# A gated cross-attention and FFN layer: the order of the first row, and where the FFN weights are rounded

## The chip, the cores and the metric

The kernel runs on one core of one Trainium2 chip. The metric is the device time of one execution in microseconds (us). The kernel before took 860.69 us (median of 3 runs, 860.03 to 862.69). A difference of under 0.3% can hardly be told from no change here.

A core has TensorE (PE: matmuls and transposes; PEld is its weight load), VectorE (DVE), ScalarE (ACT), GpSimd (POOL) and SyncE (SP, which here only issues DMAs). They run side by side and meet at semaphores. DMAs are issued by an engine's queue and carried by 16 shared DMA engines.

## The reference, cut to what matters

Sixteen batch rows, each with x of 256x256 and a context of 77x256, all float32:

```
y   = layernorm(x)                       # no weights
lat = layernorm(y)*w + b ; med = layernorm(ctx)*w' + b'
q   = lat @ Wq ; k, v = split(concat(lat, med) @ Wkv)     # 333 keys, 8 heads of 64
x1  = x + tanh(g_xattn) * (softmax(q k^T * 8) v) @ Wo
h   = gelu(lin(layernorm(x1), W_fc, b_fc, A_fc, B_fc))    # 256 -> 1024
out = x1 + tanh(g_ffn) * lin(h, W_proj, b_proj, A_proj, B_proj)
lin(x, W, b, A, B) = x @ fq(W)^T + b + 2 * (x @ A^T) @ B^T
fq(W): scale = max|W| / 127 ; w + (clip(round(w/scale), -128, 127) * scale - w)
```

The rounding of W needs the largest absolute value of the whole weight before its first element can be done.

## The kernel before, in words

All matmuls work on values split in two parts, a rounded high part (`hi`, written by ACT) and the rest (`lo`, written by DVE), in three passes (hi·hi, hi·lo, lo·hi; `three_pass`).

The order of the work is written out by hand. The constant STEPS is 16: one row of attention is 16 steps, each of one head and one tile of 128 queries. In a step PE makes scores of 128x333 in PSUM; DVE takes the negated row maximum (`neg_max`, L648); ACT takes the exponential and its sum (L744); DVE inverts the sum and scales (`probs`, L658 and L660); PE transposes the probabilities (L836) in the next step; ACT and DVE split them (L768, L587); every second step PE multiplies with v (L849) and ACT and DVE split the output of a head. DVE's order in a step is: `neg_max`, the splits of the step before, the scaling, and then its part of the fills. PE's order in a step is: scores, fills, transposes of the step before, values.

The fills are the other work, listed step by step in `FILL` (L53): for the row before the one in attention its output projection (`WO`), layer norm and transposition (`YT`) and first FFN layer (`FC`), for the row before that its second FFN layer (`PJ`), and for the row to come its layer norm (`LN`, by DVE and POOL), transposition and affine (`XT`, `XS`) and projections: four 128-wide tiles of k (`K` 0 to 3), two groups of q (`Q` 0 and 1, four heads each), three tiles of v (`V` 0 to 2). Each engine walks through the same list in order and does its own part of each item. I call the rows of attention 0 to 15, and s0 to s15 the steps of one.

Before row 0 there is one long list, `FIRST_FILL` (L74): LN, the splits of the projection weights (`SP` 0 for k, 1 for q, 2 for v), XT, XS and all nine projections of row 0. k and q go through staging tiles to the layout that the scores want, by DMAs between places of SBUF that SP issues in its own order: `lay_out_k(g)` is 4 DMAs, `lay_out_q(g)` 8, each g for four heads. Tiles K 2, K 3 and Q 1 use the same staging tiles as K 0, K 1 and Q 0, so PE waits for the first layouts (`wait_for_k(0)`, `wait_for_q(0)`) before it computes them.

The FFN weights are prepared in the fills of row 0 (`FFN_WEIGHTS`, L79). `SP` 3 splits Wo (it needs the tanh of the gates, and these come over `partition_broadcast` on POOL). `AM` 0 and 1 take the largest absolute value of each weight per partition on DVE (L680, 128x2048 each), after `AM` 1 POOL reduces over the partitions (`partition_all_reduce`, L539), and `QS` makes scale and inverse on DVE (L603, L605). `QZ` rounds a piece of 512 columns, eight pieces in all: three instructions of DVE (times inverse plus a large constant; clip on both sides; minus the constant times scale: L595 to L599), then two of POOL (minus w, plus w: L512, L514), through two buffers `quant`. `LT` transposes the LoRA B factors (DVE, L689). `FW` 0 to 7 transpose the rounded weights on PE, add the LoRA product (L960 to L968) and split the bank into the final w1 (0 to 3) and w2 (4 to 7) on ACT (L764) and DVE (L563, L694).

Of the kernel before, what the change touches and what calls it, by code (L numbers as in the profile page):

```python
# [73 lines left out]
FIRST_FILL = [("LN", 1), ("SP", 1, 0), ("SP", 1, 1), ("XT", 1), ("XS", 1), ("SP", 1, 2), ("K", 1, 0),  # L74
              ("K", 1, 1), ("Q", 1, 0), ("V", 1, 0), ("V", 1, 1), ("K", 1, 2), ("K", 1, 3), ("Q", 1, 1), ("V", 1, 2)]
# [3 lines left out]
FFN_WEIGHTS = [  # L79
    [("SP", 0, 3), ("AM", 0, 0)],  # L80
    [("AM", 0, 1), ("LT", 0, 0)],
    [("LT", 0, 1), ("QS", 0), ("QZ", 0, 0, 0)],
    [("LT", 0, 2), ("QZ", 0, 0, 1)],
    [("QZ", 0, 0, 2)],
    [("FW", 0, 0), ("QZ", 0, 0, 3)],
    [("FW", 0, 1), ("QZ", 0, 1, 0)],
    [("FW", 0, 2), ("QZ", 0, 1, 2)],
    [("FW", 0, 3), ("QZ", 0, 1, 1)],
    [("QZ", 0, 1, 3)],
# [56 lines left out]
def steps_of(b):  # L146

    if b == -1:
        return [FIRST_FILL]
    steps = [fill + extra for fill, extra in zip(FILL, FFN_WEIGHTS)] if b == 0 else FILL  # L150
    steps = [[i for i in fill if 0 <= b + i[1] < B] for fill in steps]
# [13 lines left out]
def gated_layer_kernel(nc, x, ctx_in, g_x, g_f, lat_w, lat_b, med_w, med_b, wq, wkv, wo,  # L165
                       w_fc, b_fc, a_fc, bb_fc, w_pj, b_pj, a_pj, bb_pj, out):
    stack = ExitStack()
    with stack:
# [22 lines left out]
        minus_half = sb("minus_half", [P, 3])  # L191
        affine_w = sb("affine_w", [P, 2, DT])
# [9 lines left out]
        qinv = sb("qinv", [P, 2])  # L202

# [59 lines left out]
        quant = [overlay(f"quant{a}", [P, 512], yt_place + 2048 * a)[:, :] for a in range(2)]  # L263
# [19 lines left out]
        quant_rounded, quant_ready = sem("quant_rounded"), sem("quant_ready")  # L283
# [90 lines left out]
        def _(sp):  # L374
# [28 lines left out]
            def lay_out_q(g):  # L403

                for odd, rows in enumerate(halves):
                    heads = slice(4 * g + odd, 4 * g + odd + 3, 2)
                    for half in halves:
                        for part in range(2):
                            sp.dma_start(q_full[half, part, heads, :].bitcast(F32),
                                         q_stage[rows, part, :, :].bitcast(F32)).then_inc(q_laid_out[g], 16)  # L410

            def iteration(b):
                parity = b % 2
                if 1 <= b < B:
                    staged()
                    lay_out_k(1)
                    lay_out_q(1)
                if b >= 2:
                    store(b - 2, 0)
                if b == -1:  # L420
# [45 lines left out]
        def _(pool):  # L466
# [6 lines left out]
            nc.gpsimd.memset(ident[:, :], 0.0).then_inc(pool_self, 1)  # L473
            nc.gpsimd.memset(minus_half[:, :], -0.5).then_inc(consts_ready, 1)
# [32 lines left out]
            def quantised(j, c):  # L507

                n = QUANT_ORDER.index((j, c))
                pool.wait_ge(quant_rounded, n + 1)  # L510
                w, q = (wfc_flat, wpj_flat)[j][:, c * 512:(c + 1) * 512], quant[n % 2]
                nc.gpsimd.tensor_tensor(q, q, w, ALU.subtract).then_inc(pool_self, 1)  # L512
                pool.wait_ge(*own())
                nc.gpsimd.tensor_tensor(w, q, w, ALU.add).then_inc(quant_ready, 1)  # L514

            def iteration(b):
                parity = b % 2
                for fill in PLAN[b]:
                    for name, rel, args, k in fill:
                        if name == "LN":  # L520
                            layer_norm()
                        elif name == "WO":
# [18 lines left out]
                        elif name == "QZ":  # L541
                            quantised(*args)
# [5 lines left out]
        def _(dve):  # L548
# [40 lines left out]
            def quantise(j, c):  # L589

                n = QUANT_ORDER.index((j, c))
                w, q = (wfc_flat, wpj_flat)[j][:, c * 512:(c + 1) * 512], quant[n % 2]
                if n >= 2:
                    dve.wait_ge(quant_ready, n - 1)
                nc.vector.tensor_scalar(q, w, qinv[:, j:j + 1], ROUND, ALU.mult, ALU.add).then_inc(vector_self, 1)  # L595
                dve.wait_ge(*own())
                nc.vector.tensor_scalar(q, q, ROUND + QMAX, ROUND - QMAX - 1.0, ALU.min, ALU.max).then_inc(vector_self, 1)
                dve.wait_ge(*own())
                nc.vector.tensor_scalar(q, q, ROUND, qscale[:, j:j + 1], ALU.subtract, ALU.mult).then_inc(quant_rounded, 1)  # L599

            def quantisation_scale():
# [38 lines left out]
            def iteration(b):  # L640
                parity = b % 2
                for s, fill in enumerate(PLAN[b]):
# [19 lines left out]
                    for name, rel, args, k in fill:  # L662
# [21 lines left out]
                        elif name == "QZ":  # L684
                            quantise(*args)
# [333 lines left out]
```

## Time and profile before

| What | Value |
|---|---|
| median of 3 runs | 860.69 us (860.03 to 862.69) |
| the profiled execution's own time | 858.31 us |
| its span in the profile | 856.5 us |
| mean granted TensorE clock | 0.962 of full speed |
| busy: PE, DVE, ACT, POOL | 758.8, 625.0, 564.9, 263.8 us |
| `neg_max` of s0 of row 0, of row 1, of row 2 starts at | 33.15, 108.77, 157.10 us |

Busy time adds up an engine's instructions; matmuls overlap, so a busy PE is not PE at its peak. A timeline row gives start, duration, engine, line, operation, what is written and read, and in brackets how long the engine sat idle before and what ended that ("issue" is idle time to which the profile gives no cause).

### The profile page before, as it was taken

To read this page: it belongs to the slowest core of one execution; us is meant where nothing else is said; L and a number is where in the kernel's file an instruction comes from. 1 tells how busy PE (TensorE), PEld (TensorE's weight loads), DVE (VectorE), ACT (ScalarE), POOL (GpSimd) and SP (SyncE) were. 2 spreads that over 40 slices of the span, in tenths; PEclk is the share of its full clock that TensorE was granted. 3 is DMA by queue.
4 is the path that set the end of the run, shared out by engine and by line. 5 is a ranking of instruction groups with operands and counts; after the bars stand their busy time and mean duration, and the time that the engine had idled before them with its cause. 6 is when DMAs were issued, how large, how long until landed. Compare 5 with 4: busy or idle time off the path is not lost.

```text
span 856.5 us, 15301 instructions
## 1 busy us (share of the span) xinstructions
PE 758.8 (89%) x5378; PEld 688.9 (80%) x5378; DVE 625.0 (73%) x1715; ACT 564.9 (66%) x1437; POOL 263.8 (31%) x426
## 2 busy tenths in 40 slices
PE   4519989999999999998999999999999999999776
PEld 3416878888988888887988888888888888889676
DVE  4567976959687786958697786959596886869550
ACT  4214668676776867686776767686776768677631
POOL 2035233241413333241413333331513233331423
PEclk9855989999999999999999999999999999999998
DMA  7700433415242434325142434325152334334000
GB/s 229 170 0 1 110 82 84 116 46 145 53 105 68 110 88 116 90 61 143 40 109 66 108 89 116 90 68 137 39 130 61 92 88 116 88 84 106 20 7 19
DMA packets 76259, 74.67 MB, mean 87 GB/s; under 512 B 10917, under 2 KB 75142, under 8 KB 76182
## 3 DMA queue, kind: packets, MB, share of 16 engines
q1 hardware_dynamic: 76182, 73.69, 33.9%
q8 instruction: 43, 0.70, 0.3%
q14 instruction: 34, 0.28, 0.1%
HBM read 14.02 MB, written 4.19 MB: 21 GB/s over the span
## 4 chain that ended last, share of the span: by engine, by line
DVE 44%; PE 27%; ACT 17%; issue 6%; POOL 2%; SPq 2%; DMA 1%; POOLq 0%; ACTq 0%; DVEq 0%
DVE neg_max L648 9%; DVE probs L660 8%; ACT probs L744 7%; PE g_ps L804 6%; PE g_ps L806 6%; PE g_ps L805 6%; DVE pt_lo L587 6%; DVE ot_lo L587 5%; DVE inv_sums L658 3%; DVE v L563 3%; ACT xt L730 3%; ACT L744 2%; PE g_ps L849 2%; DVE q_stage L563 2%; PE sp_ps L836 2%
## 5 line engine op out<-in xcount | busy, mean ns | idle before, releaser
L744 ACT ACTIVATE probs<-sp_ps,neg_max 128x333 f32<-128x333 f32 x256 | 138.4, 541 | 187.6 <-DVE neg_max L648 185.2
L648 DVE TENSOR_REDUCE neg_max<-sp_ps 128x1 f32<-128x333 f32 x256 | 126.1, 493 | 72.5 <-PE sp_ps L829 71.1
L836 PE MATMUL sp_ps<-ident,probs 128*128 128x128 f32 (+1 forms) x768 | 134.8, 285 | 36.0 <-DVE probs L660 33.6
L836 PEld LDWEIGHTS sp_ps<-ident,probs 128*128 128x128 f32 (+1 forms) x768 | 90.3, 145 | 72.5 <-DVE probs L660 64.7
L768 ACT ACTIVATE pt_hi<-sp_ps 128x384 fp32r<-128x384 f32 x256 | 124.7, 487 | 31.3 <-PE sp_ps L836 31.3
L587 DVE TENSOR_TENSOR pt_lo<-sp_ps,pt_hi 128x384 fp32r<-128x384 f32 x256 | 140.1, 547 | 0.6 <-ACT pt_hi L768 0.6
L829 PE MATMUL sp_ps<-k_full,q_full 128*128 128x334 f32 x512 | 134.0, 344 | 0.0
L660 DVE TENSOR_SCALAR probs<-probs,inv_sums 128x333 f32<-128x333 f32 x256 | 109.4, 427 | 9.0
L849 PE MATMUL g_ps<-pt_hi,v 128*128 128x256 f32 (+1 forms) x384 | 109.4, 314 | 0.0
L849 PE MATMUL g_ps<-pt_lo,v 128*128 128x256 f32 (+1 forms) x384 | 98.7, 284 | 0.0
L482 POOL TENSOR_SCALAR neg_mean<-moments 128x3 f32<-128x3 f32 x16 | 3.1, 195 | 289.0 <-DVE moments L616 289.0
L530 POOL TENSOR_TENSOR h_lo<-h,h_hi 128x512 fp32r<-128x512 f32 x64 | 82.2, 1284 | 5.1
L829 PEld LDWEIGHTS sp_ps<-k_full,q_full 128*128 128x128 f32 x512 | 80.7, 196 | 0.1
L528 POOL CAST h_hi<-h 128x512 fp32r<-128x512 f32 x64 | 39.2, 613 | 133.5 <-ACT h L751 133.5
L658 DVE RECIPROCAL inv_sums<-sums 128x1 f32<-128x1 f32 x256 | 41.1, 161 | 53.0 <-ACT probs L744 51.0
L804 PE MATMUL g_ps<-w_hi,h_hi 128*128 128x256 f32 x256 | 75.4, 295 | 4.5 <-POOL h_lo L530 4.5
L804 PE MATMUL g_ps<-yt_hi,w_hi 128*128 128x256 f32 x256 | 74.1, 289 | 3.2 <-DVE yt_lo L563 3.0
L849 PEld LDWEIGHTS g_ps<-pt_lo,v 128*128 128x128 f32 (+1 forms) x384 | 74.6, 194 | 0.0
L849 PEld LDWEIGHTS g_ps<-pt_hi,v 128*128 128x128 f32 (+1 forms) x384 | 73.8, 192 | 0.0
L806 PE MATMUL g_ps<-w_hi,h_lo 128*128 128x256 f32 x256 | 73.0, 285 | 0.0
L805 PE MATMUL g_ps<-w_lo,h_hi 128*128 128x256 f32 x256 | 72.9, 285 | 0.0
L806 PE MATMUL g_ps<-yt_hi,w_lo 128*128 128x256 f32 x256 | 72.4, 283 | 0.0
(127 smaller groups left out, 2010.1 us busy)
## 6 DMA issues: line engine op xcount, KB each, us to landing
q_full<-q_stage SPq DMA_DIRECT2D x256, 128.0 KB, 2.8
k_full<-k_stage SPq DMA_DIRECT2D x128, 167.0 KB, 3.0
x_in<-in_x SPq DMA_DIRECT2D x16, 256.0 KB
rows<-in_x SPq DMA_DIRECT2D x16, 256.0 KB, 3.3
out<-rows SPq DMA_DIRECT2D x32, 128.0 KB, 2.3
c_in<-in_ctx SPq DMA_DIRECT2D x16, 77.0 KB
rows<-in_L_xattn_Wkv SPq DMA_DIRECT2D x2, 512.0 KB, 5.3
wfc_in<-in_L_ffn_W_fc SPq DMA_DIRECT2D x1, 1024.0 KB, 8.8
```

What stands on the lines that cost most here:

```text
L530: nc.gpsimd.tensor_tensor(h_hl[1][:, two, :], h[:, two, :], h_hl[0][:, two, :].bitcast(F32), ALU.subtract).then_inc(h_split, 1)
L587: nc.vector.tensor_tensor(lo, source, hi.bitcast(F32), ALU.subtract).then_inc(split_sem, 1)
L648: nc.vector.tensor_reduce(neg_max[:, s % 4:s % 4 + 1], sp_ps[n % SHARED][:, 0:KEYS], AX.X, ALU.max, negate=True).then_inc(max_ready, 1)
L660: nc.vector.tensor_scalar(probs[s % 2][:, :], probs[s % 2][:, :], inv_sums[:, s:s + 1], None, ALU.mult).then_inc(p_ready, 1)
L744: nc.scalar.activation(probs[s % 2][:, :], sp_ps[n % SHARED][:, 0:KEYS], ACT.Exp, bias=neg_max[:, s % 4:s % 4 + 1], accum_out=sums[:, s:s ...
L768: nc.scalar.activation(hi, source, ACT.Copy).then_inc(pt_hi_ready, 1)
L804: nc.tensor.matmul(target, sh, mh, start=start, stop=False)
L805: nc.tensor.matmul(target, sh, ml, start=False, stop=False)
L806: return nc.tensor.matmul(target, sl, mh, start=False, stop=stop)
L829: last = nc.tensor.matmul(sp_ps[n % SHARED][:, 0:KP], q_full[:, part, head, t * P:(t + 1) * P], k_full[:, head, :], start=part == 0, stop= ...
L836: last = nc.tensor.transpose(sp_ps[n % SHARED][0:KROWS[c], c * P:(c + 1) * P], probs[n % 2][:, c * P:c * P + KROWS[c]], ident[:, :])
L849: last = nc.tensor.matmul(g_ps[k][:, 0:N], stationary, pt_hl[head % 2][part][0:KROWS[c], c, :], start=c == 0 and part == 0, stop=c == KT - ...
```

## The change

- `FIRST_FILL` is cut to K 0, K 1, Q 0 and the three V tiles. `SP` 1 comes after XS, `SP` 2 between K 0 and K 1. Both `AM` and `SP` 3 are moved into it (AM 0 after Q 0, AM 1 after V 0, SP 3 last).
- Row 0 gets a list of its own: K 2 in s0; K 3, Q 1 and QS in s1; the rounding in s2 to s6; LT in s3 to s5; FW 0 to 3 in s6 to s9. FW 4 to 7 go to s0 to s3 of row 1.
- The first layout of q is divided: SP issues the four DMAs of the even heads, ACT, after V 0, the four of the odd heads. SP lays out K 2, K 3 and Q 1 at the start of row 0. PE waits for the first layouts at the first scores, and for the second ones at s8, in every row.
- The rounding: ACT multiplies a piece of 1024 columns with the inverse scale and adds the large constant (`QR`, four pieces, in place), POOL clips it above and subtracts the constant (`QZ`, one instruction a piece, in place). The lower clip, the scale, and the minus w, plus w are gone, and so are the buffers `quant`. The scale (times the gate for w2) goes into the copies of FW: ACT's factor is `wscale`, and DVE's split is a `scalar_tensor_tensor` for all eight. LT multiplies with the inverse scale too, and QS makes `wscale` with two more small instructions.

```diff
-FIRST_FILL = [("LN", 1), ("SP", 1, 0), ("SP", 1, 1), ("XT", 1), ("XS", 1), ("SP", 1, 2), ("K", 1, 0),
-              ("K", 1, 1), ("Q", 1, 0), ("V", 1, 0), ("V", 1, 1), ("K", 1, 2), ("K", 1, 3), ("Q", 1, 1), ("V", 1, 2)]
+FIRST_FILL = [("LN", 1), ("SP", 1, 0), ("XT", 1), ("XS", 1), ("SP", 1, 1), ("K", 1, 0), ("SP", 1, 2), ("K", 1, 1), ("Q", 1, 0), ("AM", 1, 0), ("V", 1, 0), ("AM", 1, 1), ("V", 1, 1), ("V", 1, 2), ("SP", 1, 3)]
...
+FIRST_ROW = [
+    [("K", 0, 2)],
+    [("K", 0, 3), ("Q", 0, 1), ("QS", 0)],
+    [("QR", 0, 0, 0)],
+    [("QZ", 0, 0, 0), ("QR", 0, 0, 1), ("LT", 0, 0)],
+    [("QZ", 0, 0, 1), ("QR", 0, 1, 0), ("LT", 0, 1)],
+    [("QZ", 0, 1, 0), ("QR", 0, 1, 1), ("LT", 0, 2)],
+    [("QZ", 0, 1, 1), ("FW", 0, 0)],
+    [("FW", 0, 1)],
+    [("FW", 0, 2)],
+    [("FW", 0, 3)],
...
+SECOND_ROW = [
     [("FW", 0, 4)],
     [("FW", 0, 5)],
     [("FW", 0, 6)],
     [("FW", 0, 7)],
...
@@ SP, before row 0
-                    for g in range(2):
-                        staged()
-                        lay_out_k(g)
-                        staged()
-                        lay_out_q(g)
+                    staged()
+                    lay_out_k(0)
+                    staged()
+                    lay_out_q(0, (0,))
@@ POOL
-                nc.gpsimd.tensor_tensor(q, q, w, ALU.subtract).then_inc(pool_self, 1)
-                pool.wait_ge(*own())
-                nc.gpsimd.tensor_tensor(w, q, w, ALU.add).then_inc(quant_ready, 1)
+                nc.gpsimd.tensor_scalar(w, w, ROUND + QMAX, ROUND, ALU.min, ALU.subtract).then_inc(quant_ready, 1)
@@ DVE
-                nc.vector.tensor_scalar(q, w, qinv[:, j:j + 1], ROUND, ALU.mult, ALU.add).then_inc(vector_self, 1)
...
-                nc.vector.tensor_scalar(q, q, ROUND + QMAX, ROUND - QMAX - 1.0, ALU.min, ALU.max).then_inc(vector_self, 1)
...
-                nc.vector.tensor_scalar(q, q, ROUND, qscale[:, j:j + 1], ALU.subtract, ALU.mult).then_inc(quant_rounded, 1)
...
+                nc.vector.tensor_copy(wscale[:, 0:1], qscale[:, 0:1])
+                nc.vector.tensor_tensor(wscale[:, 1:2], qscale[:, 1:2], gates[:, 1:2], ALU.mult).then_inc(scale_ready, 1)
@@ ACT
+            def lay_out_first_q():
+                act.wait_ge(stage_ready, 2)
+                for half in halves:
+                    for part in range(2):
+                        act.dma_start(q_full[half, part, 1:4:2, :].bitcast(F32),
+                                      q_stage[halves[1], part, :, :].bitcast(F32)).then_inc(q_laid_out[0], 16)
...
+                            nc.scalar.activation(w, w, ACT.Identity, scale=qinv[:, j:j + 1],
+                                                 bias=round_up[:, :]).then_inc(quant_rounded, 1)
```

## Rows read from the trace of the kernel before

**Rows 1.** Windows: busy us (count) of PE, PEld, DVE, ACT, POOL; granted clock; DMA

```profile
66.00:82.00 16.00, 16.00 (x50) 10.73 (x50) 12.08 (x27) 7.67 (x19) 7.30 (x7) 0.50 0.00 1
113.00:119.00 6.00, 5.33 (x24) 4.60 (x23) 5.30 (x17) 3.40 (x10) 3.13 (x7) 0.50 0.85 199
160.00:210.00 50.00, 47.25 (x351) 43.41 (x350) 39.08 (x115) 34.93 (x90) 15.32 (x27) 1.00 0.39 97
```

**Rows 2.** Timeline of PE: start us, us, engine, line, operation

```profile
31.72 0.76 PE L829 MATMUL sp_ps<-k_full,q_full 128*128 128x334 f32 x4
...
64.58 1.09 PE L960 MATMUL g_ps<-ident,wfc_in 128*128 128x128 f32 x4 [5.97 <-POOL wfc_in L514]
```

**Rows 3.** Timeline of SP's queue

```profile
21.36 5.20 SPq L409 DMA_DIRECT2D q_full<-q_stage  x8
```

**Rows 4.** Timeline of DVE, 33 to 53 us

```profile
33.15 0.49 DVE L648 TENSOR_REDUCE neg_max<-sp_ps 128x1 f32<-128x333 f32 x1
...
35.61 1.28 DVE L580 SCALAR_TENSOR_TENSOR wo_lo<-h,gates,wo_hi 128x1024 fp32r<-128x1024 f32 x1 [0.42 <-ACT wo_hi L721]
36.82 2.28 DVE L680 TENSOR_REDUCE amax<-wfc_in 128x1 f32<-128x2048 f32 x1
...
41.22 0.75 DVE L611 BATCH_NORM_STATS2 stats<-x_in 128x6 f32<-128x256 f32 x2 [0.42 <-DMA c_in<-in_ctx]
...
44.73 0.67 DVE L689 TENSOR_SCALAR rows<-g_ps 16x512 f32<-16x512 f32 x1
...
52.24 0.17 DVE L603 TENSOR_SCALAR qscale<-amax_all 128x2 f32<-128x2 f32 x1 [4.55 <-POOL amax_all L539]
```

**Rows 5.** Timeline of POOL, 8 to 60 us

```profile
17.22 0.55 POOL L534 PARTITION_BROADCAST bpj<-bpj_in  x1 [8.41 <-issue]
...
42.74 0.20 POOL L482 TENSOR_SCALAR neg_mean<-moments 128x3 f32<-128x3 f32 x1 [24.83 <-DVE moments L616]
...
51.83 0.37 POOL L539 PARTITION_ALL_REDUCE amax_all<-amax  x1 [5.64 <-issue]
59.23 1.25 POOL L512 TENSOR_TENSOR quant<-quant,wfc_in 128x512 f32<-128x512 f32 x1 [7.02 <-issue]
```

**Rows 6.** Timeline of ACT: a split of 1024 columns

```profile
12.99 1.04 ACT L721 ACTIVATE wkv_hi<-rows 128x1024 fp32r<-128x1024 f32 x1
```

**Rows 7.** Groups of POOL's instructions: busy us, mean ns, idle before

```profile
L528 POOL CAST h_hi<-h 128x512 fp32r<-128x512 f32 x64 | 39.2, 613 | 133.5 <-ACT h L751 133.5
...
L489 POOL TENSOR_SCALAR xn<-x_in,neg_mean,rstd 128x256 f32<-128x256 f32 x32 | 17.6, 556 | 1.7
```

**Rows 8.** Timeline of POOL, then of DVE, at 78 us

```profile
78.24 1.27 POOL L514 TENSOR_TENSOR wpj_in<-quant,wpj_in 128x512 f32<-128x512 f32 x1
...
78.39 1.32 DVE L660 TENSOR_SCALAR probs<-probs,inv_sums 128x333 f32<-128x333 f32 x1
```

**Rows 9.** Timeline of PE, row 0: scores of s6, s8, s9; an FW's last part

```profile
68.15 0.91 PE L829 MATMUL sp_ps<-k_full,q_full 128*128 128x334 f32 x2
...
79.03 0.91 PE L829 MATMUL sp_ps<-k_full,q_full 128*128 128x334 f32 x2
...
85.32 0.47 PE L829 MATMUL sp_ps<-k_full,q_full 128*128 128x334 f32 x2
...
89.62 1.13 PE L968 MATMUL g_ps<-rows,h 16*128 16x256 f32 x4
```

**Rows 10.** Timeline of DVE: `neg_max` of rows 1 to 3

```profile
108.77 0.49 DVE L648 TENSOR_REDUCE neg_max<-sp_ps 128x1 f32<-128x333 f32 x1
...
110.47 0.49 DVE L648 TENSOR_REDUCE neg_max<-sp_ps 128x1 f32<-128x333 f32 x1
...
117.34 0.50 DVE L648 TENSOR_REDUCE neg_max<-sp_ps 128x1 f32<-128x333 f32 x1
...
190.62 0.49 DVE L648 TENSOR_REDUCE neg_max<-sp_ps 128x1 f32<-128x333 f32 x1
...
204.81 0.49 DVE L648 TENSOR_REDUCE neg_max<-sp_ps 128x1 f32<-128x333 f32 x1
```

More of the change, by code:

```diff
@@ L95 @@
     [],
+    [],
+    [],
+    [],
+    [],
+    [],
+    [],
+    [],
+    [],
+    [],
+    [],
 ]
-QUANT_ORDER = [(i[2], i[3]) for step in FFN_WEIGHTS for i in step if i[0] == "QZ"]
+QUANT_ORDER = [(i[2], i[3]) for step in FIRST_ROW for i in step if i[0] == "QR"]
 TAKES = {"XT": DT, "FC": 1, "WO": 1, "YT": 1, "Q": 1, "K": 1, "V": 1, "LT": 1, "FW": 1, "O": 1}
@@ L149, in steps_of @@
         return [FIRST_FILL]
-    steps = [fill + extra for fill, extra in zip(FILL, FFN_WEIGHTS)] if b == 0 else FILL
-    steps = [[i for i in fill if 0 <= b + i[1] < B] for fill in steps]
+    extras = {0: FIRST_ROW, 1: SECOND_ROW}.get(b, [[]] * STEPS)
+    steps = [[i for i in fill if 0 <= b + i[1] < B] + extra for fill, extra in zip(FILL, extras)]
     for s, fill in enumerate(steps):
@@ L202, in gated_layer_kernel @@
         qinv = sb("qinv", [P, 2])
+        wscale = sb("wscale", [P, 2])
         x_in = sb("x_in", [P, RT, D])
@@ L401, in lay_out_k, with lay_out_q @@
                                      k_stage[rows, part, :, :].bitcast(F32)).then_inc(k_laid_out[g], 16)
-            def lay_out_q(g):
-                for odd, rows in enumerate(halves):
+            def lay_out_q(g, odds=(0, 1)):
+                for odd in odds:
                     heads = slice(4 * g + odd, 4 * g + odd + 3, 2)
@@ L409, in lay_out_q @@
                             sp.dma_start(q_full[half, part, heads, :].bitcast(F32),
-                                         q_stage[rows, part, :, :].bitcast(F32)).then_inc(q_laid_out[g], 16)
+                                         q_stage[halves[odd], part, :, :].bitcast(F32)).then_inc(q_laid_out[g], 16)
             def iteration(b):
                 parity = b % 2
-                if 1 <= b < B:
+                if 0 <= b < B:
                     staged()
                     lay_out_k(1)
+                    if b == 0:
+                        staged()
                     lay_out_q(1)
@@ L473, in _ @@
             nc.gpsimd.memset(ident[:, :], 0.0).then_inc(pool_self, 1)
+            nc.gpsimd.memset(round_up[:, :], ROUND)
             nc.gpsimd.memset(minus_half[:, :], -0.5).then_inc(consts_ready, 1)
@@ L521, in iteration @@
                             layer_norm()
+                        elif name == "QZ":
+                            quantise(*args)
                         elif name == "WO":
@@ L762, in iteration @@
                             act.wait_ge(g_to_scalar, tok.due(g_to_scalar))
-                            gate = gates[:, 1:2] if name == "FW" and args[0] >= 4 else 1.0
-                            nc.scalar.activation(hi, source, ACT.Copy, scale=gate).then_inc(hi_ready, 1)
+                            factor = wscale[:, args[0] // 4:args[0] // 4 + 1] if name == "FW" else 1.0
+                            nc.scalar.activation(hi, source, ACT.Copy, scale=factor).then_inc(hi_ready, 1)
+                            if b == -1 and name == "V" and args[0] == 0:
+                                lay_out_first_q()
                     if transposes:
@@ L819, in wait_for_q, with scores @@
                 pe.wait_ge(q_laid_out[g], tok.due(q_laid_out[g], 16 * 8))
-            def scores(n, last_row):
+            def scores(n):
                 head, t = divmod(n % STEPS, RT)
+                if n == 0:
+                    wait_for_k(0)
+                    wait_for_q(0)
                 if n % STEPS == STEPS // 2:
-                    if last_row:
-                        wait_for_k(1)
+                    wait_for_k(1)
                     wait_for_q(1)
@@ L870, in fill_item @@
                         pe.wait_ge(xt_split, tok.due(xt_split))
-                        if row >= 0:
-                            wait_for_k(1)
-                    if name == "K" and args[0] == 2:
+                    if name == "K" and args[0] == 2 and rel == 1:
                         wait_for_k(0)
-                    if name == "Q" and args[0] == 1:
+                    if name == "Q" and args[0] == 1 and rel == 1:
                         wait_for_q(0)
@@ L981, in iteration @@
                     if run_scores:
-                        scores(n, b == B - 1)
+                        scores(n)
                     for item in fill:
```

70 lines of the change are left out of this document (32 added, 38 removed).

## The prediction

> **What bounds the kernel now.** I read the windows first. In steady rows PE is busy 47.25 of 50 us at the full granted clock, 1.00 [rows 1]: from row 1 on PE is the bound, and one row takes about 47.7 us (`neg_max` of s0 at 157.10, in the table of times, and at 204.81 [rows 10]). The change leaves that part alone. The start is different: `neg_max` of s0 of row 0 starts at 33.15 [rows 4], that of row 1 at 108.77 [rows 10], so row 0 takes 75.6 us, 28 more than a steady one. The timelines say why. Before s0 stand all nine projections and both layouts; the scores start at 31.72 [rows 2]. In s0 DVE has the split of Wo and the first maximum, 1.28 and 2.28 us [rows 4]. Then DVE idles 4.55 us for POOL's reduction over partitions [rows 4], which itself starts 5.64 us after POOL's last work, and the first rounding starts after 7.02 more [rows 5]; PE idles 5.97 for the rounded weights [rows 2]. From then the clock stays at 0.50 (1.2 GHz) from 66 to 82 with PE busy in all of it [rows 1].
>
> **The start.** The list before row 0 loses K 2, K 3 and Q 1 and the waits on the layouts, and gets both maxima and the split of Wo. Two chains race. (a) The layout: q's 8 DMAs issued from 21.36 for 5.20 us [rows 3] ended in PE's next use of the staging tile at 28.8 (the last issue at about 25.9 and 2.9 to land). Half of them now go out from ACT, in parallel, but ACT gets to them only after V 0, so I expect the last landing between 26.3 and 28.5, and scores then. (b) DVE: Q 0's split ends at about 19.6 (0.7 earlier than before, since SP 1 and SP 2 no longer stand before K 0); then maximum 2.28, V 0's split 0.67, maximum 2.28: 24.8. POOL reduces (0.37 [rows 5]) and broadcasts (0.55 and about 0.3): 26.1. ACT makes tanh and Wo's high part (0.2 and about 1.1 by [rows 6]): 27.4; DVE's split 1.28: 28.7. Both end near 28.8, so s0 starts there: 33.15 - 28.8 = 4.3 us gained. Bounds: 3.3 (ACT's four DMA issues hold V 1 and V 2 up by a microsecond more) to 5.5.
>
> This needs POOL's "issue" time before the reduction to be hidden. It shows three times after a change between ordinary and cross-partition instructions (8.41, 5.64, 7.02), and not at 42.74, where the layer norm starts 0.1 us after its moments though a broadcast was POOL's last work [rows 5]: there the cost lay under a wait of 24.83 us. So I take it to begin when POOL's earlier work ends, at 8.8, long before the maxima at 24.8. The switch back falls into 26 to 34, before the second layer norm needs POOL at about 34.7.
>
> **Row 0.** (1) s0 to s5. A step of attention alone takes 1.70 us (108.77 to 110.47 [rows 10]): 6 x 1.70 = 10.2. DVE's own work in them: two splits of k at about 0.5, one of q at 0.67, the layer norm 1.4 (three operations from 41.22 [rows 4]), QS about 0.75 (four small ones at 0.17 [rows 4] and their waits), LT 0.6 twice and 0.4: 5.8. ACT's four QR, each 1.04 by [rows 6], come before the copy of the transposed probabilities for which DVE waits; mostly they run while DVE scales and splits, so of 4.2 us I let 1.1 show. Bounds 0 and 4.2. (2) POOL's QZ: 1024 columns, not in the trace. From the cast of 512 in 0.613 and the scaling of 256 in 0.556 [rows 7] it is 1.2 to 2.2 us; I take 1.9, nearer to the second, a tensor_scalar too. Four of them are 7.6 us of POOL where 16 instructions of 1.3 were, and FW 0 needs but the first. What they cost is DVE time: at 78.39 `probs` took 1.32 instead of 0.40, and ended with POOL's instruction that had begun at 78.24 [rows 8]. Per QZ at most 2.0 us; I take 0.7 for all four, as `probs` of the same step starts before QZ does. Bounds 0 and 8. s0 to s5 are thus 10.2 + 5.8 + 1.1 + 0.7 = 17.8 us. (3) s6 to s8 have XT and FW, FW, and K, K and FW, just what s6 to s8 had: PE's own row of work, at the low clock, takes 68.15 to 85.32 = 17.2 us [rows 9]. The rounding of DVE that stood beside it goes, but PE was the later one. (4) s9 has Q and FW 3 at the full clock: Q about 1.45, FW 1.6 (the last part 1.13 [rows 9], the transposes 0.5), scores and transposes 0.6: 3.6. (5) s10 to s15 are now as in a steady row: 190.62 to 204.81 = 14.2 [rows 10]. Row 0: 17.8 + 17.2 + 3.6 + 14.2 = 52.8 us instead of 75.6: 22.8 gained.
>
> The Trainium skill, SBUF — State Buffer, in its part on the shared port pair, says that a DVE instruction in a two-port mode and a GpSimd instruction exclude each other for a whole instruction, whichever starts first. The trace agrees: the stall above ended with POOL's instruction. If each QZ met one `probs` right at its start, the sum would be 7 us smaller by that rule.
>
> **What row 1 pays.** FW 4 to 7 move into s0 to s3, which took 117.34 - 108.77 = 8.6 us [rows 10]. s0 becomes PE's 0.3 + 1.6 + 0.3 + 0.7 = 2.9, s1 (with the layer norm) 3.6. For s2 and s3 the clock decides. It was 0.50 from 113 to 119 already [rows 1], after row 0's last projections, with attention alone; and FW with attention did not lift it in 66 to 82 [rows 1]. So I take 0.50 for s2 and s3: by [rows 9], s6 to s8 without their XT and K, about 5.0 and 4.1. Sum 15.6: 7.0 us lost. At the full clock s2 and s3 would be 2.9 each, and the slow WO step behind them 1.2 shorter: 1.9 lost in all, the other bound.
>
> The other edits cost nothing that counts: `wscale` in the copies replaces a constant, the memset of the constant runs at the start of POOL, and the second layouts (from about 35 to 46) are due at s8 at 55.
>
> **Sum.** 4.3 + 22.8 - 7.0 = 20.1 us. Made against the profiled execution, 858.3 gives 838.2; the median stands 2.4 higher, so 840.6 us for the median.
>
> **The rivals.**
> (A) The clock stays up in row 1: 5.1 more gained, 835.5. For it: the clock was back by 85.32, where scores take 0.47 instead of 0.91 [rows 9], and stayed through FW 4 to 7 behind it. Against: there K, Q and V stood beside them. Chance 0.27.
> (B) POOL's issue time begins at the wait and isn't hidden. The reduction then starts 5.6 us after the second maximum, DVE gets to s0 at 34.3, and start and sum lose 5.5: 846. For it: 5.64 and 7.02 alike stand in front of a first use. Against: 42.74 [rows 5]. Chance 0.15. The trace shows 5.64 in front of it, and no run here shows on which side of a wait it falls when the wait is the longer one.
> (C) Row 0's first steps are worse than summed: QZ blocks `probs` in each of four steps (up to 7 more) and QR shows in full (3 more). At half of that, 845.6. For it: the stall at 78.39. Against: QR and QZ follow the exponential, and `probs` too. Chance 0.13.
> (D) The other side: the clock does not come back. With PE busy 47.25 of 50 us in steady rows [rows 1], a row at 1.2 GHz takes some 40 us more. From half a row on the gain is gone; a whole row gives about 880. It decides in row 1, between FW 7 and the first-layer matmuls of s8. For it: 16 us of busy PE at 0.50 [rows 1]. Against: WO's matmuls brought it back after 119, and every later row has them. Chance 0.03.
> (E) The early start does nothing, as the layouts or Wo's split end at the old 33: then the gain is 16, 845. It is no change in sign. Chance 0.04.
>
> **How the numbers follow.** The forecast has 0.38, its own range 836 to 844. 832 to 848 takes in A, B, C and E and the bounds of QR and QZ but for their far ends. All but D, and a little of unforeseen loss, are faster by more than 0.3% (2.6 us, about what a measurement here can tell from no change): faster 0.95, same 0.02, slower 0.03.
>
> **What would show it.** `neg_max` of s0 at 28 to 29.5; POOL's reduction within half a microsecond of the second maximum (B: 5.6 later). `neg_max` of s0 of row 1 near 81.6, of row 2 near 137. QZ of 1.2 to 2.2 us and `probs` instructions over 0.5 us beside them (C). No wait of PE on POOL for the weights. The clock at 0.50 between s2 of row 1 and WO (right) or 1.00 (A). Steady rows still 47.7 us; if they are not, the forecast is wrong as a whole.

## The result, and the profile after

The changed kernel took 829.49 us (median of 4 runs, 828.34 to 831.86), the kernel before 860.36 beside it: ratio 0.964, 95% interval 0.9612 to 0.9669. That is 30.9 us faster; the forecast was 20.1, and 829.5 lies under the low end of the range, 832. Profiled executions: 829.06 us with a span of 827.3, against 858.31 with 856.5.

First the line of the page with the granted clock in 40 slices of 20.7 us.

```profile
span 827.3 us, 15268 instructions
PEclk9889999999999999999999999999999999999887
```

The clock is low in two places only, the first 50 us and the last 50. Three rows of DVE's timeline give the account: `neg_max` of s0 of rows 0, 1 and 2.

```profile
30.00 0.50 DVE L658 TENSOR_REDUCE neg_max<-sp_ps 128x1 f32<-128x333 f32 x1 [1.53 <-PE sp_ps L860]
...
75.69 0.49 DVE L658 TENSOR_REDUCE neg_max<-sp_ps 128x1 f32<-128x333 f32 x1
...
125.04 0.49 DVE L658 TENSOR_REDUCE neg_max<-sp_ps 128x1 f32<-128x333 f32 x1
```

| Term (us gained) | forecast | measured |
|---|---|---|
| start: 33.15 [rows 4] to 30.00 | 4.3 | 3.2 |
| row 0: 75.6 to 45.7 | 22.8 | 29.9 |
| row 1: 48.3 to 49.35 | -7.0 | -1.0 |
| rows 2 to 15 and the tail: 699.4 to 702.2 | 0 | -2.8 |
| sum (the difference of the spans is 29.2) | 20.1 | 29.3 |

Row 0 by its parts, each the distance between `neg_max` starts: s0 to s5 16.5 (forecast 17.8), s6 to s9 15.0 (20.8), s10 to s15 14.2 (14.2). Row 1: s0 to s3 11.3 (15.6), and s4 2.8 where it was 4.18. The steady rows are 47.69 as before. So the surplus lies in two places, s6 to s9 of row 0 (5.8) and s0 to s4 of row 1 (5.7 with the slow WO step), and in both the forecast had put the clock at 0.50. The windows show what it did; columns as in [rows 1].

```profile
40.00:43.50 3.50, 2.77 (x15) 2.46 (x13) 3.20 (x9) 3.29 (x7) 3.50 (x2) 0.53 1.01 228
43.50:47.00 3.50, 3.43 (x17) 2.87 (x15) 3.25 (x8) 3.46 (x8) 3.50 (x1) 0.50 0.49 106
47.00:51.00 4.00, 4.00 (x23) 2.57 (x21) 1.66 (x4) 3.49 (x10) 4.00 (x3) 1.00 0.00 2
53.50:64.00 10.50, 10.50 (x65) 8.21 (x64) 9.27 (x25) 7.66 (x21) 1.33 (x1) 1.00 0.43 104
```

Apart from 26.6 to 33.4 us, at the start of attention, it was low from 40.2 to 47.0, came back 0.4 us after FW 0 began in s6 (46.62), and stayed at 1.00 until 777.5. Before, it had been low from 24.0 to 27.5, from 37.7 to 82.1 and again from 112.8 to 119.6 [rows 1].

The start, on PE, SP, ACT and DVE:

```profile
29.07 0.90 PE L860 MATMUL sp_ps<-k_full,q_full 128*128 128x334 f32 x2 [6.42 <-DMA q_full<-q_stage]
...
21.33 4.18 SPq L428 DMA_DIRECT2D q_full<-q_stage  x4
...
19.92 4.15 ACTq L740 DMA_DIRECT2D q_full<-q_stage  x4
...
27.18 1.28 DVE L599 SCALAR_TENSOR_TENSOR wo_lo<-h,gates,wo_hi 128x1024 fp32r<-128x1024 f32 x1 [0.83 <-ACT wo_hi L731]
```

DVE was ready at 28.46, as summed (28.7). But PE's first scores waited for q until 29.07. Four DMAs on each of two queues took 4.18 and 4.15 us to issue, 1.04 each in the mean, where eight on SP alone took 5.20, or 0.65 each [rows 3]. So issuing was slower while both did it, and little was won by the division. `neg_max` itself came 0.93 us after the scores began.

POOL and ACT in the preparation of the weights:

```profile
24.75 0.37 POOL L560 PARTITION_ALL_REDUCE amax_all<-amax  x1 [15.94 <-DVE amax L690]
...
35.79 0.20 POOL L503 TENSOR_SCALAR neg_mean<-moments 128x3 f32<-128x3 f32 x1 [10.06 <-DVE moments L626]
...
39.59 7.49 POOL L533 TENSOR_SCALAR wfc_in<-wfc_in 128x1024 f32<-128x1024 f32 x2 [0.17 <-ACT wfc_in L785]
47.05 7.78 POOL L533 TENSOR_SCALAR wpj_in<-wpj_in 128x1024 f32<-128x1024 f32 x2
...
38.27 1.23 ACT L785 ACTIVATE wfc_in<-wfc_in,round_up,qinv 128x1024 f32<-128x1024 f32 x1
...
42.98 0.49 DVE L670 TENSOR_SCALAR probs<-probs,inv_sums 128x333 f32<-128x333 f32 x1
```

The reduction begins 0.14 us after the second maximum ends (22.34 + 2.27 = 24.61): the 5.64 us that stood in front of it [rows 5] are gone under the wait of 15.94. So are the 7.02, and rival B is out. A QZ takes 3.8 us in the mean (3.75 for the first pair, 3.89 for the second), twice what I took (1.9) and above my bound of 2.2; a QR 1.23 (1.04). And still `probs` beside a QZ takes 0.40, 0.49 at most: rival C's stall is not there either.

### The profile page after: what moved, and what is told of

Read it like the earlier page. It is cut to its first block, busy times and chain, and to the rows that moved or that the text cites. A ratio compares the mean times of both kernels' runs of the same rounds, so it can differ in the third digit from the quotient of the medians.

```text
span 827.3 us, 15268 instructions
## 1 busy us (share of the span) xinstructions
PE 749.3 (91%) x5378; PEld 684.8 (83%) x5378; DVE 612.0 (74%) x1693; ACT 568.8 (69%) x1441; POOL 258.4 (31%) x415
## 4 chain that ended last, share of the span: by engine, by line
DVE 44%; PE 24%; ACT 17%; issue 5%; SPq 2%; DMA 1%; POOL 1%; POOLq 0%; ACTq 0%; DVEq 0%
DVE neg_max L658 9%; DVE probs L670 8%; ACT probs L763 7%; PE g_ps L833 6%; DVE pt_lo L606 6%; PE g_ps L835 6%; PE g_ps L834 5%; DVE ot_lo L606 4%; DVE inv_sums L668 3%; DVE v L582 3%; ACT xt L749 3%; ACT L763 2%; PE g_ps L880 2%; DVE q_stage L582 2%; ACT h L770 2%
## 5 line engine op out<-in xcount | busy, mean ns | idle before, releaser
L867 PE MATMUL sp_ps<-ident,probs 128*128 128x128 f32 (+1 forms) x768 | 133.0, 282 | 17.8 <-DVE probs L670 16.2
L797 ACT ACTIVATE pt_hi<-sp_ps 128x384 fp32r<-128x384 f32 x256 | 124.6, 487 | 27.6 <-PE sp_ps L867 27.5
L551 POOL TENSOR_TENSOR h_lo<-h,h_hi 128x512 fp32r<-128x512 f32 x64 | 82.2, 1284 | 5.1
```

The source lines that it names most:

```text
L551: nc.gpsimd.tensor_tensor(h_hl[1][:, two, :], h[:, two, :], h_hl[0][:, two, :].bitcast(F32), ALU.subtract).then_inc(h_split, 1)
L797: nc.scalar.activation(hi, source, ACT.Copy).then_inc(pt_hi_ready, 1)
L867: last = nc.tensor.transpose(sp_ps[n % SHARED][0:KROWS[c], c * P:(c + 1) * P], probs[n % 2][:, c * P:c * P + KROWS[c]], ident[:, :])
```

## The experiments

I call the runs e1 to e6, c1, c2, d1, d2, f1 and f2, as marked below. Times are medians beside runs of the kernel before on the same chip (862.79 us for e1 to e4, 862.41 for e5, e6, c1 and c2, 861.26 for d1, d2, f1 and f2), so runs of different groups are compared by their ratios. Where a row or step begins is read from one trace of each; the trace of the kernel before is its 858.31 us execution.

**The two halves of the change.** Only the start (e1): the new `FIRST_FILL`, layouts and AM/SP 3 before row 0; the old rounding, with FW 0 to 7 in row 0.

```diff
-    [("QZ", 0, 0, 0), ("QR", 0, 0, 1), ("LT", 0, 0)],
+    [("LT", 0, 1), ("QS", 0), ("QZ", 0, 0, 0)],
...
+                nc.vector.tensor_scalar(q, q, ROUND + QMAX, ROUND - QMAX - 1.0, ALU.min, ALU.max).then_inc(vector_self, 1)
```

> The kernel before with only the start of the change: the short list before row 0 (both maxima and the split of Wo in it), K 2, K 3 and Q 1 in s0 and s1, the layout of q divided between SP and ACT. The rounding stays in eight pieces of five instructions. Theory T (the gain is made of stalls taken away, and of TensorE's clock, which comes back earlier when PE has no long gap before the first FW): the start at 30.0 and the reduction off the path are here too, so most of the 30.9 us should be here; but DVE rounds (about 1.4 us a step in eight steps) and POOL needs two instructions a piece, so PE still waits a little for the weights and the clock returns late: 840 to 846. Rival R (the gain lies mostly in the rounding taken off DVE): 850 or more.

Measured: 844.22 us, ratio 0.9792 (0.9769 to 0.9816), as T expected. Row 2 begins at 141.88, 15.2 earlier than before.

Only the rounding (e2): the old order before row 0, the new QR/QZ and the scale in the copies.

```diff
-    [("K", 0, 3), ("Q", 0, 1), ("QS", 0)],
-    [("QR", 0, 0, 0)],
+    [("AM", 0, 1)],
+    [("QS", 0), ("QR", 0, 0, 0)],
```

> The other half: before's start (all nine projections first, maxima in s0 and s1), the new rounding (four pieces, ACT and POOL, scale in the copies), FW 0 to 3 in s6 to s9, FW 4 to 7 in s10 to s13. T: POOL's 5.6 us before the reduction and 7 us after it stay on the path, DVE loses 8 x 1.4 = 11 us of rounding and PE's gap before FW 0 stays over 5 us, so the clock stays at 0.50 through s6 and s7: 847 to 852. R: 840 or less, as most of the 30.9 us is here.

Measured: 854.07 us, 0.9887 (0.9861 to 0.9913), 2 us above T's range. Row 2 begins at 152.21, 4.9 earlier. s6 to s9 of row 0 took 7.84, 4.25, 6.04 and 4.30 = 22.4 us, no less than before (6.42, 4.98, 5.22, 4.11 = 20.7), with the clock at 0.50 from 61.5 to 75.1; 3.13 of the 22.4 are a wait of PE for the weights.

Both, but FW 4 to 7 left in s10 to s13 of row 0 (e3):

```diff
-SECOND_ROW = [
-    [("FW", 0, 4)],
...
+SECOND_ROW = [[] for _ in range(16)]
```

> The changed kernel with FW 4 to 7 back in s10 to s13 of row 0, nothing else. T (FW counts as work for the clock when it stands beside attention at 2.4 GHz): without FW the clock falls in row 1 as it did before (0.50 around s2 to s4, s4 about 4.2 us instead of 2.8); row 0 grows by about 3.5 us, row 1 shrinks by 2.7 less 1.4: 829.5 + 2.2 = 831.7. Rival, the step of my forecast (FW in row 1 drops the clock, attention alone does not): the clock stays at 1.00 in row 1 here and the kernel is at 829 or less.

Measured: 831.63 us, 0.9638 (0.9617 to 0.9659). Row 2 begins at 128.51, 28.6 earlier than before. In these traces the halves alone give 15.2 + 4.9 = 20.1, and 8.5 us come only when both are made. Of these, 6.7 lie in s6 to s9 of row 0, where before, e1, e2 and e3 took 20.7, 20.0, 22.4 and 15.0. Another 2.9 lie in row 1 (48.3, 49.1, 49.1 and 47.0 us), mostly because e1 and e2 each had a second fall of the clock there, late in the row; that may be how the falls happened to lie. The ratios show less: the halves take off 0.0208 and 0.0113 and both 0.0362, which leaves 0.0041, 3.5 us, with an uncertainty about as large. So that something comes only together is shown step by step in s6 to s9; its size in the whole is not.

FW 4 to 7 cost 6.0 us in s10 to s13 (3.78, 4.29, 3.31, 3.80 against 2.29, 2.69, 2.11, 2.11), not the 3.5 expected, and moving them brings row 2 forward by 3.5 us in the traces. In the time of the whole that does not show: 0.9638 here, 0.964 for the changed kernel (though e4 below, with FW in row 1 and one more edit, took 4.0 us less than e3 on the same chip). The clock did fall in row 1 here, where the forecast had it, but from 85.2 to 88.7 only, and s4 took 2.90, not 4.2. So T's total came out with terms that did not.

**The order of the layouts.** All of q's first layout on SP (e4):

```diff
-                    lay_out_q(0, (0,))
+                    lay_out_q(0)
...
-                            if b == -1 and name == "V" and args[0] == 0:
-                                lay_out_first_q()
```

> The changed kernel with all eight DMAs of the first layout of q on SP again, none on ACT. Theory D (the 16 DMA engines are the bound there, 0.90 to 1.06 busy from 20 to 28 us): scores of s0 start within 0.5 us of the 28.99 of the changed kernel, same time, 829.5. Rival I (the issue time of the queue is the bound): the last issue moves from 24.5 to 26 and scores start 1 to 2 us later, 831.

Measured: 827.59 us, 0.9591 (0.9569 to 0.9612). PE and SP:

```profile
28.85 0.90 PE L858 MATMUL sp_ps<-k_full,q_full 128*128 128x334 f32 x2 [5.21 <-DMA q_full<-q_stage]
...
21.33 5.21 SPq L428 DMA_DIRECT2D q_full<-q_stage  x8
```

The scores start 0.22 earlier than with two queues, as Theory D has it, but the time is not the same: 0.9591 against 0.964, about 4 us, with intervals that just touch. The traces show 0.35 of it at row 2, most in s6 of row 0 (5.09 us instead of 5.40). The division to ACT gained nothing and may have cost something.

Then, still all on SP, the scores of s0 wait for the even heads alone (c1):

```diff
-                    wait_for_q(0)
+                    pe.wait_ge(q_laid_out[0], tok.due(q_laid_out[0], 16 * 4))
...
+                    if name == "Q" and args[0] == 1 and rel == 0:
+                        pe.wait_ge(q_odd, 16 * 4)
```

> A better start: the first layout of q all on SP, the even heads' four DMAs first, and PE waits before s0 for these four alone, for the odd heads' only before Q 1. T: the even heads land at about 26.5, so the scores of s0 no longer wait for q and DVE's own list (free at 28.4) sets neg_max of s0: 28.5 instead of 30.0, 828.0. Rival: the transfers share the DMA engines, so the even heads land hardly earlier than all eight, and nothing changes: 829.5.

Measured: 826.74 us, 0.9609 (0.9559 to 0.9658). The scores did start at 26.44, but `neg_max` of s0 only at 29.75, not 28.5: now DVE's own list ended last, at 29.8, as the split of Q 0 on DVE had ended at 20.98 instead of 19.62. This end lies anywhere from 19.6 to 21.0 in the traces of kernels that are the same up to there, so a difference of a microsecond between two starts is no effect of an edit by itself.

And with the split of Wo (`SP` 3) moved from `FIRST_FILL` into s0 as well (c2):

```diff
-    [("K", 0, 2)],
+    [("K", 0, 2), ("SP", 0, 3)],
```

> The same, with the split of Wo moved from the list before row 0 into s0. T: DVE is free at 26.0 and the first scores are there at 26.5, so neg_max of s0 starts at about 27; s0 grows by the 1.6 us of DVE less its own waits of 1.1: another 0.9 us, 827. Rival: s0 grows by all that the start gains (ACT's 1.15 us stand in front of K 2's copy): as c1.

Measured: 827.63 us, 0.9594 (0.956 to 0.9627). `neg_max` of s0 began at 27.34, but s0 took 4.62 instead of 2.12, and row 2 began at 124.32 against 124.16: DVE's 1.28 us and ACT's 1.15 are paid in either place. To settle whether the early even heads gain anything, the changed kernel (f1) and c1's version (f2) ran on one chip:

> The changed kernel again, on the same chip as the next one: 829.5 us, 0.964 of before.

> The changed kernel with all of q's first layout on SP and the scores of s0 waiting for the even heads alone (the odd ones are waited for at Q 1 in s1), again, beside the changed kernel on one chip. Its row 2 began 0.9 us earlier than that of the changed kernel, and its last part kept the full clock for longer. If both last: 826.5 to 828, 1.5 to 3 us faster than the changed kernel. If it was the chip: within 1 us of it.

Measured: changed kernel 830.69 us (829.11 to 831.82, 4 runs), 0.9636 (0.961 to 0.9663); even heads first 827.06 (825.02 to 830.50, 6 runs), 0.9597 (0.9571 to 0.9624). 3.6 us between the medians, though the intervals overlap. Row 2 begins at 126.57 and 123.41. Of these 3.2 us, 1.2 is the start (`neg_max` at 30.19 and 29.00), and 1.35 a fall of the clock in the first (97.5 to 100.9, s8 and s9 of row 1 took 8.11 and 4.51 instead of 7.49 and 3.78), which the changed kernel's first trace does not have. I count 1 to 2 us as this version's own, against the changed kernel. But f2 differs from it in two things, and the one queue alone (e4) stands at 0.9591, with c2 at 0.9594 and this version at 0.9597 and 0.9609: what the early even heads add to the one queue is not shown, and which of these is the fastest can't be told.

**Were the weights late, would the clock stay low?** Three more clips by POOL in front of the first QZ (e5):

```diff
+                if QUANT_ORDER.index((j, c)) == 0:
+                    for _ in range(3):
+                        nc.gpsimd.tensor_scalar(w, w, ROUND + QMAX, 0.0, ALU.min, ALU.subtract).then_inc(pool_self, 1)
+                        pool.wait_ge(*own())
```

> The changed kernel with three more instructions of POOL of the same kind and size before the first piece's own (they clip again what is to be clipped and subtract zero), so that the first rounded weights come 3 x 3.75 = 11 us later, at about 54.6 instead of 43.3, and PE waits some 7 us in s6 before FW 0. Theory T (a long gap of PE takes the clock to 0.50, and FW beside attention does not bring it back before the next projections): the kernel loses the wait and then s6 and s7 at the low clock too, 7 + 3 to 5 us: 839 to 842. Rival (the clock at FW does not depend on the gap): it loses the wait alone, 836 or less, with the clock at 1.00 in s7.

Measured: 840.82 us, 0.9743 (0.9709 to 0.9778), within T's range; by the ratios it is 8.9 us over the changed kernel. PE:

```profile
55.18 1.08 PE L993 MATMUL g_ps<-ident,wfc_in 128*128 128x128 f32 x4 [9.38 <-POOL wfc_in L537]
56.20 2.07 PE L996 MATMUL g_ps<-rows,h 16*128 16x512 f32 x2
...
61.72 1.19 PE L996 MATMUL g_ps<-rows,h 16*128 16x512 f32 x2
```

Row 2 begins 11.4 us later than in the changed kernel, 9.4 of which are this wait. The clock, 0.50 from 48.2, was back at 61.9 (the product of FW 1 took 1.19 instead of 2.07), 6.7 us after PE had work again, and not after 17 as before [rows 2, 9]. So T's time was right and its clock only for s6: s7 took 3.36 us, against 2.74 in the changed kernel. The gap does put FW 0 at 0.50 for its first 6.7 us, which the changed kernel had only for 0.4. But a gap in PE's work alone does not explain a low clock of 44 us.

**What kept the clock down before, and what it cost.** Two experiments on the kernel before. 20 idle-filling matmuls in front of FW 0's wait (d1):

```diff
+                    if n == 0:
+                        for _ in range(20):
+                            nc.tensor.matmul(g_ps[k][:, 0:KP], wkv_hl[0][:, 0, 0:P], xt_hl[0][:, 0, 0:KP], start=True, stop=True)
                     pe.wait_ge(quant_ready, ffn_banks[n][2])
```

> The kernel before, with 20 matmuls of 128 rows and 334 columns (results thrown away) on TensorE in front of FW 0's wait for the rounded weights, where it sat idle for 5.97 us. Open is what kept the clock at 0.50 from 66 to 82 us. Theory I (the idle stretches ahead of FW 0 held it down): the clock is back at 1.00 by about 66 us and stays, the scores of s6 to s9 lie 11 to 13 us apart instead of 17.2, and the whole is 4 to 6 us faster than before. Rival R (FW's own work does: the LoRA product with 16 rows of 128 keeps TensorE busy for 2.07 us at a time, and the clock is not lifted over it): the clock is at 0.50 again or still for most of 66 to 82, s6 to s8 take 15 to 17 us, and the whole is within 2 us of before.

And the LoRA product with 128 rows in place of 16 (d2):

```diff
-                        last = nc.tensor.matmul(g_ps[k][:, :], lora_a[:, t * P:(t + 1) * P],
-                                                lora_bt[:, f * 512:(f + 1) * 512], start=False, stop=True)
+                        last = nc.tensor.matmul(g_ps[k][:, :], ident[:, :], wfc_in[:, 4 * f:4 * f + 2, :],
+                                                start=False, stop=True)
```

> The kernel before, with the LoRA product of FW 0 to 3 (16 rows of 128, 512 columns, f32) replaced by a product of the same 512 columns with 128 rows (the unit matrix times a piece of W_fc): the LoRA part of w1 is left out and a piece of the weight comes in instead. TensorE's busy time is the same by its columns (2.07 us at the low clock). Rival R: the clock is back near 68 to 72 us, s6 to s8 take 11 to 14 us instead of 17.2, and the whole is 3 to 6 us faster than before. Theory I: the clock comes back at 82 as before, s6 to s8 take 17, and the whole is within 1 us of before.

Measured: 861.60 us, 1.0008 (0.9987 to 1.0028), and 861.03 us, 0.9992 (0.9973 to 1.0011). In d1 the clock was 1.00 from 60.8 to 67.6, 0.50 from 67.6 to 77.9, and 1.00 from there. It rose 0.4 us after the filling matmuls began (60.38), so they can hardly have lifted it, but it held while they ran; the stretch from FW 0 (66.69), behind 2.90 us of idle time, was low again. In d2 it was back at 70.5 instead of 82.1, and stayed until row 1. That part went as R expected. The time did not: Theory I had 4 to 6 us for d1 and R 3 to 6 for d2, and there were none; s6 to s8 took 15.9 us in both.

That 16 rows of 128 hold the clock down is not shown by this alone. With 16 rows each time, the clock was back this long after FW 0 began: 17.5 us before, 12.5 in e2, 11.2 in d1, 6.7 in e5, 5.8 in e1 (low once more from 64.8 to 71.6). The last two are near the 3.7 of d2, and each is a single trace. The windows say why no time was gained. Windows of s6 to s8 (from `neg_max` of s6 to that of s9), first the kernel before, then the one with 128 rows:

```profile
70.00:86.90 16.90, 16.90 (x70) 12.24 (x69) 13.53 (x30) 9.31 (x23) 7.87 (x6) 0.64 0.07 15
```

```profile
72.30:88.20 15.90, 11.14 (x70) 8.67 (x69) 13.16 (x30) 8.96 (x23) 7.88 (x6) 1.00 0.03 8
```

PE's busy time falls from 16.9 to 11.1, and the steps hardly move: 6.41, 4.99, 4.52 against 6.42, 4.98, 5.22. DVE's timeline of d2 shows why.

```profile
80.35 1.32 DVE L660 TENSOR_SCALAR probs<-probs,inv_sums 128x333 f32<-128x333 f32 x1
81.70 0.69 DVE L563 TENSOR_TENSOR w_lo<-g_ps,w_hi 128x512 fp32r<-128x512 f32 x1
82.31 0.48 DVE L595 TENSOR_SCALAR quant<-wpj_in,qinv 128x512 f32<-128x512 f32 x1
82.82 0.43 DVE L597 TENSOR_SCALAR quant<-quant 128x512 f32<-128x512 f32 x1
83.29 0.49 DVE L599 TENSOR_SCALAR quant<-quant,qscale 128x512 f32<-128x512 f32 x1
83.69 0.50 DVE L648 TENSOR_REDUCE neg_max<-sp_ps 128x1 f32<-128x333 f32 x1
```

The rounding sits between the split of FW and the next `neg_max` without idle time; PE, now early, waits for DVE instead:

```profile
85.94 0.39 PE L804 MATMUL g_ps<-xt_hi,wq_hi 128*128 128x256 f32 x1 [2.16 <-DVE k_stage L563]
```

So DVE and PE at half clock were about equally late there. In s6 to s9, the full clock without the new rounding gives 0.7 us (d2, 20.0 against 20.7). The new rounding without the full clock gives 1.4 (e2, 22.4 less the wait of 3.13 for the weights, which the late start of the old order brings; its clock was back in s8). Both give 5.7 (20.7 to 15.0). By DVE's rows the rounding is 1.38 a step in s6 to s9 (82.31 to 83.69), 5.5 in all, and the stall of 0.92: a little more than the 5.0 that the full clock alone leaves.

**POOL's forms.** After the last QZ, six more instructions on scratch (e6):

```diff
+                            (scr, w, ROUND + QMAX, ROUND, ALU.min, ALU.subtract),
+                            (scr, scr, ROUND + QMAX, ROUND, ALU.min, ALU.subtract),
+                            (scr, scr, 1.5, 0.25, ALU.mult, ALU.add),
+                            (scr, scr, 1.5, 0.25, ALU.add, ALU.subtract),
+                            (scr, scr, neg_mean[:, 0:1], rstd[:, 0:1], ALU.add, ALU.mult),
+                            (scr[:, 0:512], scr[:, 0:512], 1.5, 0.25, ALU.min, ALU.subtract)):
```

> The changed kernel with six POOL instructions added behind the last QZ, on a scratch tile, while POOL is otherwise idle: min and subtract with two constants on 1024 columns into another tile; the same in place; multiply and add with two constants; add and subtract; add and multiply with two scalars from SBUF (the form of the layer norm); min and subtract on 512 columns. QZ took 3.75 us where I had put 1.9. Theory M (the operation min is slow on POOL): the first two take 3.7, 512 columns 1.9, the others 1.5. Rival P (instructions in place are slow): the first takes 1.5, all others 3.7. Rival W (1024 columns of any such form take 3.7, as the cost is per element and the layer norm's 256 hid it): all of 1024 take 3.7. It also shows which of them hold up DVE's probs instructions. Time within 1 us of 829.5, as nothing waits for them.

Measured: 828.52 us, 0.9607 (0.9561 to 0.9653), so 15 us more of POOL cost nothing that shows. POOL, in the order of the list above:

```profile
54.91 3.63 POOL L544 TENSOR_SCALAR scr<-wpj_in 128x1024 f32<-128x1024 f32 x1
58.63 3.63 POOL L544 TENSOR_SCALAR scr<-scr 128x1024 f32<-128x1024 f32 x1
62.34 1.05 POOL L544 TENSOR_SCALAR scr<-scr 128x1024 f32<-128x1024 f32 x1
63.48 3.65 POOL L544 TENSOR_SCALAR scr<-scr 128x1024 f32<-128x1024 f32 x1
67.23 1.21 POOL L544 TENSOR_SCALAR scr<-scr,neg_mean,rstd 128x1024 f32<-128x1024 f32 x1
68.52 1.92 POOL L544 TENSOR_SCALAR scr<-scr 128x512 f32<-128x512 f32 x1
```

The two operations decide. Minimum and subtraction take 3.63 us for 1024 columns, addition and subtraction 3.65, but multiplication and addition 1.05, with constants all three, and addition and multiplication with two numbers from SBUF 1.21. So it isn't the constants, nor that QZ works in place (3.63 out of place), nor a fixed cost (1.92 for half the columns). It isn't the minimum alone either, as Theory M had it: the pair without one is as slow. What the slow pairs share is the subtraction in second place; a subtraction by itself was not tried. `probs` beside these six took 0.40 to 0.50.

## Why the prediction was wrong

The sign, the places of the gain and most steps of row 0 were right. The size was not, by 10.8 us in the medians and 9.2 in the profiled executions, and nearly all of it is one assumption made twice.

**The failed step: the clock in s6 to s8 and in row 1.** The forecast took over 17.2 us for s6 to s8 from [rows 9], "PE's own row of work, at the low clock", and 0.50 for s2 and s3 of row 1. It read the low clock as belonging to these steps. It depends on what PE did just before them: once weights and scores come on time, PE's work in s4 and s5 (transposes, values, scores) fills 43.5 to 47.0 and the clock is back 0.4 us after FW 0 begins; with 9.38 us of waiting put there (e5) the same FW 0 ran at 0.50 for 6.7. The traces do not settle it to the microsecond: e6, the same kernel up to 54.8 us, was at 0.50 again from 48.1 to 51.5, and its s6 took 5.40 all the same. 5.8 us too many in row 0, 4.3 in s0 to s3 of row 1 and 1.4 in its s4. That is rival A, which I had at 0.27, and it held for row 0 too, where A was not thought of. The argument for 0.50 in row 1, "FW with attention did not lift it in 66 to 82", drew on a stretch with a cause of its own: there the clock came back 17.5 us after FW 0 began (82.1, FW 0 at 64.58 [rows 2]), but 3.7 us after with 128 rows in the LoRA product (70.5, FW 0 at 66.85), and 6.7 after in e5 with 16. What kept it down for so long before stays open. In row 1 the fall is real but not regular: 3.4 us long in e3 and in the changed kernel's second trace, absent in its first.

**"But PE was the later one."** This was read from PE's busy time alone, 16.00 of 16.00 [rows 1]. It was half the truth: with PE at full clock the same steps take nearly as long, for DVE's rounding (d2). In the changed kernel both limits fell at once. Had I looked at which of the two would have been late without the other, I would have seen a gain of 5 us that hangs on the clock, and given rival A its true width: 829 instead of 835.5. (The 835.5 has a slip of its own. By its terms row 1 at the full clock loses 2.9 + 3.6 + 2.9 + 2.9 - 8.6 - 1.2 = 2.5 us, not 1.9, so A stood at 836.1. The 1.0 measured lies under both.)

**The start** gained 3.2 instead of 4.3. DVE's chain came within 0.3 us of its sum; the layout did not, since ACT's and SP's DMAs took 1.04 us each to issue beside each other. e4 shows that one queue does as well. And the sum set `neg_max` at the start of the scores, with nothing for the scores themselves: 0.93 us here, 1.43 before (31.72 [rows 2] to 33.15 [rows 4]).

**QZ and QR.** 3.8 and 1.23 us instead of 1.9 and 1.04. The nearest row, POOL's scaling of 256 columns in 0.556 [rows 7], adds and multiplies, and such a pair was the fast one (1.21 for 1024); QZ takes the minimum and subtracts. The miss cost nothing: s0 to s5 came to 16.5, under the 17.8 summed, as QR hid almost wholly and QZ held up no `probs`. (DVE's own work was summed 0.4 too high: its terms give 5.4, not 5.8.) PE met finished weights at FW 0: four QZ end at 54.8, the first at 43.3. What a first one 11 us later costs is e5's: 11.4 us at row 2, 8.9 by the ratios.

On the stall the Trainium skill, SBUF — State Buffer, under Who interferes with whom, has DVE's two-port instructions and GpSimd's exclude each other. Here the trace shows no such thing for QZ: `probs` began inside instructions of 3.8 us and took 0.40 to 0.49, though 0.61 and 0.74 twice in e2. For the old tensor_tensor it does: 1.32 in the kernel before, ended 0.2 us after POOL's instruction [rows 8], and 1.32 again in d2's trace above. Whether `probs` is in a two-port mode no run shows, and none separates the form of POOL's instruction from its place.

**POOL's issue time** was hidden, as taken. The Trainium skill, GPSIMD Engine Reference, under Wrapper-ucode dispatch, puts about 6 us on the first call of a freshly loaded kernel. Before, 5.64 us stood there, which agrees in size; in the changed kernel none of it shows behind a wait of 15.94. That fits a cost that begins when POOL's earlier work ends, as the forecast took it. In d1, d2 and e2, 5.7 to 5.8 us stand in front of the reduction too, though broadcasts had run before it, so it is not one cost for all cross-partition work.

**The tail** lost 2.8 us that nothing forecast. From row 2 to row 15 both kernels take 621.9 us, so it lies behind the start of row 15: 80.3 us instead of 77.6. In the last 50 us the mean clock was 0.80, against 0.90 before. Windows of nearly equal work, first the kernel before, then the changed one:

```profile
806.50:856.50 50.00, 35.31 (x241) 32.74 (x241) 18.00 (x50) 16.38 (x42) 13.51 (x20) 0.90 0.03 11
```

```profile
777.00:827.00 50.00, 38.46 (x240) 35.95 (x238) 16.13 (x47) 15.51 (x39) 11.75 (x18) 0.80 0.03 11
```

Three falls of 6.8 us stand there, three of 3.4 before. All fourteen traces tell the same, whichever kernel they are of: with 10.2 us at 0.50 behind the start of row 15 the rest took 77.6 us (the kernel before), with 13.7 it took 78.2 (e6), with 17.1 78.3 to 79.1 (e1, e2, e3, e5, c1), with 20.5 80.3 (the changed kernel, f2), with 23.9 81.0 (d2, e4, c2), and with 27.3 82.1 to 82.2 (d1, f1). The kernel before, with the small edits of d1 and d2, has long tails as well, so the 2.8 us are how the falls lay in the two traces, and no cost of the change. What makes a fall there no run shows.

## What to carry to other kernels

A stretch at the low clock is not a property of its instructions alone: ask what the engine did ahead of it, and whether the change removes that; then work the stretch out at both levels. Where two engines are both nearly full, price the steps with each one's load removed alone and with both removed, as the gain may come only together (in s6 to s9 here 0.7 and 1.4 us alone, 5.7 together). On GpSimd look for a row with the same two operations before scaling a duration by columns. And before two traces are compared at their ends, compare their time at the low clock there.

## What the runs showed of the hardware

- How long the clock stays at 0.50 once PE has work again differs for the same FW work: 0.4 us in the changed kernel, 5.8 in e1, 6.7 in e5, 12.5 in e2 and 17.5 in the kernel before. With 128 rows instead of 16 in the LoRA product it was 3.7 (d2). These are single traces, and the cause of the long ones stays open.
- Where the granted clock is low differs between runs of one kernel: 0.50 at 40.2 to 47.0 us in one trace of the changed kernel, 39.5 to 42.9 and 97.5 to 100.9 in the other.
- The time from the start of row 15 to the end follows the time at 0.50 in it: 77.6 us with 10.2 of it, 82.1 to 82.2 with 27.3.
- GpSimd's tensor_scalar on 1024 columns of f32 (e6): minimum and subtraction 3.63 us, addition and subtraction 3.65, multiplication and addition 1.05, addition and multiplication with numbers from SBUF 1.21.
- DMA issue between places of SBUF: 0.65 us each on SP alone, 1.04 in the mean on SP and on ACT when both issue.
